# Experts stage of a vision tower kernel: gates applied to the tokens in front of the up projection, spread by DMA, with two experts between changes of TensorE tiling

## The diff under test

The gates of a unit are transposed in f32, written to DRAM and read back by DMA, repeated over 64 partitions for each image: for each group of four experts two transfers of 64 partitions x 2048 f32 (512 KB each). VectorE computes (token + 1) * gate for each expert, three experts ahead, into four buffers. The up projection takes these as input; its weights have had the mean over the channels removed and b1/64 added to each row, so the 1 brings in b1 * gate and the rest of it vanishes. ScalarE makes the relu from PSUM into four buffers. The up projections of two experts, then the down projections of two, follow each other on TensorE. The down projections of even and odd units have banks of their own, and b2 is added by four f32 products. The selection matrices, the three-part bf16 split and the old bias correction are gone.

```diff
-    w.add("mo_b1r", b1_rows.reshape(P, FF).T)
-    w.add("mo_b2r", b2_rows.reshape(P, C))
+    w.add("mo_b2r", np.tile(np.repeat(np.asarray(x["L1_ffn_b2"]), 4, axis=0), (2, 1)))
...
-    GS = 64
-    HID, GB, Y, M = 0, 4, 6, 7
+    GE = 4
+    NGRP = NE // GE
+    HID, Y, GL, M = 0, 4, 6, 7
+    RX = 4
...
+    gx = one("gx", NE * UT)
+    xg = one("xg", RX * UT)
+    hid = one("hid", RX * 2 * UT)
...
+    gates_dram = nc.dram_tensor("mo_gates", (2, 2, NE * UT), F32, kind="Internal").ap()
...
+        def put_gates(g, s):
+            sp.wait_ge(S["gts"], g + 1).then_inc(S["held"], 1)
+            sp.wait_ge(S["xg"], past((g - 1) * NE)).then_inc(S["held"], 1)
+            sp.dma_start(gates_dram[s].rearrange("m (e k) -> (m e k)", e=NE).rearrange("(r k) -> r k", k=P), gts[s]).then_inc(S["gput"], 16)
+
+        def spread_gates(g, s, k):
+            if k == 0:
+                sp.wait_ge(S["gput"], 16 * g + 16).then_inc(S["held"], 1)
+            sp.wait_ge(S["xg"], past((g - 1) * NE + GE * k + GE)).then_inc(S["held"], 1)
+            for m in range(2):
+                src = gates_dram[s, m, GE * k * UT:GE * (k + 1) * UT]
+                sp.dma_start(gx[64 * m:64 * m + 64, GE * k * UT:GE * (k + 1) * UT], src.unsqueeze(0).broadcast_to([64, GE * UT]))\
+                  .then_inc(S[f"gin{k}"], 16)
+
+        put_gates(0, 0)
+        for k in range(NGRP):
+            spread_gates(0, 0, k)
+
+        def body(i, s, first=False, last=False):
+            n = 2 * i + s
+            if not last:
+                put_gates(n + 1, 1 - s)
+                for k in range(NGRP):
+                    spread_gates(n + 1, 1 - s, k)
+            if not first:
+                store(i, 1 - s, n - 1)
+
+        sweep(sp, body)
+        store(NU // 2 - 1, 1, NU - 1)
...
         def turn_gates(g, s):
-            pe.wait_ge(S["gl"], g + 1)
-            pe.wait_ge(S["ha"], past(g - 1))
+            pe.wait_ge(S["g"], g + 1)
+            nc.tensor.transpose(ps[:, GL, P:2 * P], gate[s], K("ident")).then_inc(S["gtp"], 1)
+
+        def output_biases(n, s):
+
+            pe.wait_ge(S["ev"], past(n - 1))
+            pe.wait_ge(S["gts"], n + 1)
             for t in range(QT):
-                m = nc.tensor.transpose(turned(M)[:, P * t:P * t + P], g3[s][:, P * t:P * t + P], ident16[:, :])
-            m.then_inc(S["gtp"], 1)
-
-        def output_biases(n, s):
-
-            pe.wait_ge(S["ev"], n)
-            for k in range(3):
-                mm(ps[:, Y, :], b2p[:, k, :], gts[s], start=(k == 0), stop=False)
-
-        def spread_gate(n, s, e):
-            if e == 0:
-                pe.wait_ge(S["gts"], n + 1)
-            pe.wait_ge(S["gbs"], n * NE + e)
-            for img in range(2):
-                lo = GS * img
-                m = mm(ps[:, GB + img, :], sel[lo:lo + PARTS * NE, P * e:P * e + P], gts[s][lo:lo + PARTS * NE, :], start=True, stop=True)
-            m.then_inc(S["gb"], 1)
+                mm(ps[:, Y + s, P * t:P * t + P], b2m[:, t, :], gts[s], start=(t == 0), stop=False)
 
         def up(n, s, e):
-            if e == 0:
-                pe.wait_ge(S["hs"], n + 1)
             pe.wait_ge(S["rel"], past(n * NE + e - 1))
+            pe.wait_ge(S["xg"], n * NE + e + 1)
+            at = (e % RX) * UT
             for img in range(2):
                 lo = 64 * img
-                m = mm(ps[:, HID + 2 * (e % 2) + img, :], stage[lo:lo + 64, FF * e:FF * e + FF], hs[s][lo:lo + 64, :], start=True, stop=True)
+                m = mm(ps[:, HID + 2 * (e % 2) + img, :], stage[lo:lo + 64, FF * e:FF * e + FF], xg[lo:lo + 64, at:at + UT], start=True, stop=True)
             m.then_inc(S["hid"], 1)
 
         def down(n, s, e):
             pe.wait_ge(S["rel"], n * NE + e + 1)
+            at = (e % RX) * 2 * UT
             for img in range(2):
-                m = mm(ps[64 * img:64 * img + 64, Y, :], w2c[:, C * e:C * e + C], hid[e % 2][:, UT * img:UT * img + UT],
+                m = mm(ps[64 * img:64 * img + 64, Y + s, :], w2c[:, C * e:C * e + C], hid[:, at + UT * img:at + UT * img + UT],
                        start=False, stop=(e == NE - 1))
             m.then_inc(S["y"], 1)
 
...
+        logits(0, 0)
+        pe.wait_ge(S["dg"], 1)
+        for k in range(NE * FF // CH):
+            mm(ps[:, k, :], K("centre"), stage[:, CH * k:CH * k + CH], start=True, stop=False)
+            mm(ps[:, k, :], K("ones")[:, 0:P], diag[:, CH * k:CH * k + CH], start=False, stop=True).then_inc(S["vm"], 1)
+        turn_gates(0, 0)
+        pe.wait_ge(S["vs_"], NE * FF // CH)
         pe.wait_ge(S["w2c"], 1)
-        for k in range(2):
-            m = mm(ps[:, k, :], W("mo_b1r"), w2c[:, CH * k:CH * k + CH], start=True, stop=True)
-        m.then_inc(S["ct"], 1)
-        logits(0, 0)
-        pe.wait_ge(S["id16"], 1)
-        turn_gates(0, 0)
-        pe.wait_ge(S["sel"], 1)
-        spread_gate(0, 0, 0)
-        pe.wait_ge(S["dsel"], 1)
-        up(0, 0, 0)
-        pe.wait_ge(S["b2l"], 1)
+        pe.wait_ge(S["b2m"], 2)
+        for e in range(2):
+            up(0, 0, e)
+
+        def body(i, s, first=False, last=False):
+            n = 2 * i + s
+            o = 1 - s
+            for e in range(0, NE, 2):
+                for k in (e + 2, e + 3):
+                    if k < NE:
+                        up(n, s, k)
+                    elif not last:
+                        up(n + 1, o, k - NE)
+                if e == 0:
+                    output_biases(n, s)
+                down(n, s, e)
+                down(n, s, e + 1)
+                if e == 2 and not last:
+                    logits(n + 1, o)
+                if e == 4 and not first:
+                    turn_sums(n - 1, o)
+                if e == 8 and not last:
+                    turn_gates(n + 1, o)
+                if e == 10 and not first:
+                    turn_tokens(n - 1, o)
+
+        sweep(pe, body)
+        turn_sums(NU - 1, 1)
+        turn_tokens(NU - 1, 1)
...
+        def gates(g, s):
+            act.wait_ge(S["gtp"], g + 1)
+            act.wait_ge(S["gput"], past(16 * g - 16))
+            act.wait_ge(S["y"], past((g - 1) * NE))
+            A(gts[s], ps[:, GL, P:2 * P], ACT.Copy).then_inc(S["gts"], 1)
+
+        def relu(n, s, e):
+            act.wait_ge(S["hid"], n * NE + e + 1)
+            act.wait_ge(S["y"], past(n * NE + e + 1 - RX))
+            at = (e % RX) * 2 * UT
+            b = HID + 2 * (e % 2)
+            A(images(hid[:, at:at + 2 * UT]), ps[:, b:b + 2, :], ACT.Relu).then_inc(S["rel"], 1)
...
+        tokens(0, 0, 0)
+        for k in range(NE * FF // CH):
+            act.wait_ge(S["vm"], k + 1)
+            A(stage[:, CH * k:CH * k + CH], ps[:, k, :], ACT.Copy).then_inc(S["vs_"], 1)
...
+                relu(n, s, e)
                 if e == 3:
                     biased_tokens(n, s)
                 if not first:
-                    if e == 5:
+                    if e == 6:
                         square_sums(n - 1, o)
-                    if e == 7:
+                    if e == 9:
                         rstd(n - 1, o, "va", "ra")
-                    if e == 13:
+                    if e == 14:
                         square(n - 1, o)
-                    if e == 14:
+                    if e == 15:
                         rstd(n - 1, o, "vz", "rz")
                 if not last:
                     if e == 1:
                         tokens(i + s, o, n + 1)
-                    if e == 6:
+                    if e == 7:
                         exp(n + 1, o)
-                    if e == 13:
+                    if e == 10:
                         gates(n + 1, o)
...
-        def gated(n, s, e):
-
-            dve.wait_ge(S["hid"], n * NE + e + 1)
-            dve.wait_ge(S["gbs"], n * NE + e + 1)
-            dve.wait_ge(S["y"], past(n * NE + e - 1))
-            at = HID + 2 * (e % 2)
-            V.scalar_tensor_tensor(images(hid[e % 2]), ps[:, at:at + 2, :], nb1[:, e:e + 1], images(gbs[e % 2]), ALU.max, ALU.mult)\
-             .then_inc(S["rel"], 1)
+            V.tensor_tensor(by_expert(gate[s]), by_tile(g1[s]), by_tile(g2[s]), ALU.add).then_inc(S["g"], 1)
+
+        def gated(n, i, s, e):
+
+            if e % GE == 0:
+                dve.wait_ge(S[f"gin{e // GE}"], 32 * n + 32)
+            if e == 0:
+                dve.wait_ge(S["hs"], n + 1)
+            dve.wait_ge(S["hid"], past(n * NE + e + 1 - RX))
+            at = (e % RX) * UT
+            V.scalar_tensor_tensor(xg[:, at:at + UT], hs[s], 1.0, gx[:, e * UT:(e + 1) * UT], ALU.add, ALU.mult).then_inc(S["xg"], 1)
 
         def residual(f, s):
 
             dve.wait_ge(S["y"], NE * (f + 1))
             dve.wait_ge(S["fat"], past(f))
-            V.tensor_tensor(fs[:, :], ps[:, Y, :], hs[s], ALU.add).then_inc(S["ev"], 1)
+            V.tensor_tensor(fs[:, :], ps[:, Y + s, :], hs[s], ALU.add).then_inc(S["ev"], 1)
...
```

(154 more changed lines are left out.)

18 lines of the change are left out of this document (removed).

## The program it belongs to

```python
def _L1_ffn_ref(x, gate_w, gate_b, w1, b1, w2, b2, gamma, beta):
    gate_logits = x @ gate_w + gate_b                       # 16 experts
    topk_vals, topk_idx = jax.lax.top_k(gate_logits, 2)
    topk_w = jax.nn.softmax(topk_vals, axis=-1)
    h = jax.nn.relu(jnp.einsum('bsh,ehf->bsef', x, w1) + b1)      # 64 -> 128
    expert_out = jnp.einsum('bsef,efh->bseh', h, w2) + b2         # 128 -> 64
    sel = jnp.take_along_axis(expert_out, topk_idx[:, :, :, None], axis=2)
    moe = jnp.sum(topk_w[..., None] * sel, axis=2)
    y = x + moe
    mu = jnp.mean(y, axis=-1, keepdims=True)
    var = jnp.var(y, axis=-1, keepdims=True)
    return (y - mu) / jnp.sqrt(var + EPS) * gamma + beta
# the last stage of the network
h = _layernorm(h + _L1_ffn_ref(h, ...), axis=-1)
```

## The kernel as it stood

| | before |
|---|---|
| time, median of three | 2374.76 us |
| the profiled execution: its own time / its span | 2376.47 us / 2374.7 us |
| TensorE busy, whole span | 2014.5 us (85%) |
| VectorE busy, whole span | 1707.7 us (72%) |
| ScalarE busy, whole span | 1385.4 us (58%) |
| a stretch of 38 us in the experts stage (1990 to 2028) | TensorE 36.93, VectorE 29.02, ScalarE 22.06 us busy; DMA share 0.03, 7 GB/s |
| granted TensorE clock in that stretch | 1.00 of full speed |
| VectorE, gated relu (L1928) | 256 times, mean 1282 ns |
| ScalarE, copy of the spread gate (L1797) | 256 times, mean 1020 ns |

### Profiler output for the unedited kernel

One profiled execution on the slowest core, in us unless ns is written; L12 is line 12 of the kernel. 1 busy time (PEld: TensorE's weight loads), 2 busy tenths in 40 slices (PEclk: granted clock), 3 DMA queues, 4 the chain that ended last, 5 costly groups with the idle time before them and its releaser, 6 DMA issues. The chain is left out here.

```text
span 2374.7 us, 40518 instructions
## 1 busy us (share of the span) xinstructions
PE 2014.5 (85%) x12862; PEld 974.4 (41%) x12862; DVE 1707.7 (72%) x3753; ACT 1385.4 (58%) x2587; POOL 634.7 (27%) x759
## 2 busy tenths in 40 slices
PE   6998888888988888887776778877699999999997
PEld 2333333333335555654444555555322222232222
DVE  2897877877884565557998575576567777777775
ACT  4665545545636777766776656665445555555553
POOL 5997877877950000000000100100000000000000
PEclk9999989999997899988999789987799999999999
DMA  5787866876850000000000100000000000000000
GB/s 197 228 230 212 217 196 195 226 208 191 231 139 1 1 0 0 0 0 1 0 0 0 27 1 0 0 0 0 0 1 5 10 5 9 4 9 4 9 5 14
DMA packets 77256, 152.98 MB, mean 64 GB/s; under 512 B 25680, under 2 KB 27728, under 8 KB 72784
## 3 DMA queue, kind: packets, MB, share of 16 engines
q1 hardware_dynamic: 77136, 151.30, 22.5%
HBM read 138.69 MB, written 12.58 MB: 64 GB/s over the span
## 5 line engine op out<-in xcount | busy, mean ns | idle before, releaser
L1928 DVE SCALAR_TENSOR_TENSOR mo_hid<-psum,mo_nb,mo_gbs 128x1024 f32<-128x1024 f32 x256 | 328.1, 1282 | 138.2 <-ACT mo_gbs L1797 97.1
L1797 ACT ACTIVATE mo_gbs<-psum 128x1024 f32<-128x1024 f32 x256 | 261.1, 1020 | 226.4 <-PE psum L1700 226.4
L257 PE MATMUL psum<-tok_x,tok_wkc 64*64 64x256 f32 x2048 | 284.3, 397 | 60.6 <-DVE tok_zp L704 45.8
L257 PE MATMUL psum<-tok_x,tok_wvc 64*64 64x256 f32 x2048 | 283.5, 397 | 3.8 <-DVE tok_zp L704 3.7
L1715 PE MATMUL psum<-mo_hid,mo_w2c 128*64 128x512 f32 x1024 | 276.6, 618 | 7.4 <-DVE mo_hid L1928 5.3
L1449 POOL TENSOR_TENSOR ho_mr<-ho_vps,ho_tab 128x256 f32<-128x256 f32 x32 | 23.3, 728 | 924.9 <-ACT ho_vps L1398 924.8
L1709 PE MATMUL psum<-mo_hs,mo_stage 64*128 64x512 f32 x1024 | 264.1, 594 | 0.3 <-DVE mo_dsel L1983 0.3
L257 PEld LDWEIGHTS psum<-tok_x,tok_wkc 64*64 64x64 f32 x2048 | 129.7, 135 | 273.0 <-issue 233.2
L689 DVE TENSOR_TENSOR tok_kq<-psum,tok_qs 128x512 f32<-128x512 f32 x256 | 174.6, 682 | 87.6 <-PE psum L257 87.4
L381 POOL TENSOR_TENSOR tok_zh<-tok_zp 128x256 f32<-128x256 f32 x256 | 199.0, 778 | 20.8 <-DVE tok_zp L704 20.5
L1855 POOL TENSOR_TENSOR mo_ya<-mo_ya,weights_sb 128x512 f32<-128x512 f32 x16 | 20.6, 1285 | 638.1 <-DVE mo_ya L1943 638.1
(11 more groups left out here) (299 smaller groups left out, 4323.3 us busy)
## 6 DMA issues: line engine op xcount, KB each, us to landing
tok_wide<-tok_shared SPq DMA_DIRECT2D x256, 256.0 KB, 6.8
tok_x<-x SPq DMA_DIRECT2D x32, 1024.0 KB, 8.2
tok_x<-x SPq DMA_DIRECT2D x64, 512.0 KB, 5.4
tok_shared<-tok_share SPq DMA_DIRECT2D x32, 256.0 KB, 4.2
out<-mo_yb SPq DMA_DIRECT2D x64, 64.0 KB, 1.6
weights_sb<-weights_in SPq DMA_DIRECT2D x1, 1789.0 KB, 8.9
consts_sb<-consts SPq DMA_DIRECT2D x1, 1042.0 KB, 5.1
mo_stage<-experts_up SPq DMA_DIRECT2D x2, 512.0 KB, 6.5
```

Source lines behind the costliest of these rows:

```text
L257: return nc.tensor.matmul(out, lhsT, rhs, start=start, stop=stop, **kw)
L1797: A(images(gbs[e % 2]), ps[:, GB:GB + 2, :], ACT.Copy).then_inc(S["gbs"], 1)
L1928: V.scalar_tensor_tensor(images(hid[e % 2]), ps[:, at:at + 2, :], nb1[:, e:e + 1], images(gbs[e % 2]), ALU.max, ALU.mult)\
```

## Timing with the edit

The edit cost 2.8% of the run time.

The changed kernel takes 2441.86 us (median of four, 2437.12 to 2452.43) against 2375.47 us for the kernel before in the same comparison: a ratio of 1.0285, interval 1.025 to 1.032. It is 66 us slower, against a forecast of 62 us faster. The profiled execution took 2437.12 us with a span of 2435.4 us, 60.7 us above that of before.

The account below looks back on a forecast made before the run. TensorE bounds the expert stage: units fall from 39.6 us to 32.5 of work plus about 2.9 of waits, 35.4, so sixteen save 67 us; setup loses 5. Forecast 2313 us, 8 in 10 between 2280 and 2350.

Parts of the forecast that it names:

- the arrival of the first group against TensorE's need: End of each unit: next unit's first gates ready about 9 us after the gate transpose, TensorE needing them after about 8.8.
- The strongest way to slower: 4 MB of gates per unit arrive late, four experts per 10.5 us; 42 us units, end near 2420 us; slower overall 0.06.
- Removing the gate spread from TensorE: Expert stage on TensorE: dropping the gate spread saves 0.23 us per expert, of 2.19 us from start to start.
- a unit without waits: TensorE's work on 1024 tokens in the expert stage: 29.6 + 2.9 = 32.5 us.
- The output bias in four f32 products: Added to TensorE in each unit: priced like the four f32 transposes at 0.58 us.
- the price of a pair of ups: TensorE, paired experts: second up 0.87 us where tiling stays; two experts 0.95 + 1.01 + 2 x 0.87 = 3.70 us.
- The waits inside the unit: TensorE's idle time per unit: about 2.9 us in all, including 1.4 kept from the old kernel.
- the relu behind the gate copy: ScalarE in each unit: relu 11 stands behind the gate copy, a wait of 0.7 us.
- the fourth product behind the residual: VectorE in each unit: its fourth product stands behind the residual addition, a wait of 0.6 us.
- The setup: Ahead of the first unit: eight more f32 products, 7 us, first gates' trip partly replacing old bias setup; net 5 us lost.

## Review

### Why the prediction was wrong

**The main cause.** The prediction said 2313 us, a gain of 62 us; the kernel took 2441.86 and lost 66. The cause is that the gates of the next unit come back from DRAM about 1.8 us after TensorE wants them, in every unit, and that this small lateness is amplified to 6.4 us. The prediction had put about 0.2 us on it. A unit thus lost 6.35 us and gained 1.80 by the rest of the change, 4.55 net; over 13 steady units that is 59 of the 60.7 us between the two traces. With the gates of four experts loaded only once and used everywhere (an output that is not the network's) a steady unit fell from 44.30 to 37.95 us, and the kernel to 2352.92 us against 2377.46 for the kernel before beside it. With only the gate transpose moved two experts forward, the output kept, the unit fell to 37.33 us and the kernel was 1.4% faster than before: ratio 0.986, interval 0.983 to 0.989.

**The step that failed: the arrival of the first group against TensorE's need.** The prediction added a put of 1.6 us, a group of 6.5 and a product, "about 9 us after the gate transpose", and set it against a need "after about 8.8". The need was nearly right: the last downs ended 9.3 us after the transpose's start. The arrival was not. From the start of the transpose to the put's issue 1.1 us passed, which the sum had left out. The put's landing was seen after 1.8, the group took 7.4 against 6.5 for a weight load of the same size, and the product 0.7: TensorE could start 11.1 us after the transpose began. The difference of two sums of about 9 us was read as almost no wait, and one term left out and one 0.9 too small made it 1.8 us.

**The step that was missing: what stands behind the wait.** The prediction added a late gate as its own lateness and nothing more. VectorE and ScalarE are queues in program order: VectorE's centring stood behind the product that waits for the gates, ScalarE's square behind the centring, relu 15 behind the square, and up 1 needs the bank that relu 15 frees. That made a second pause of 2.05 us. After a pause of 1.82 us, 1.1 us of work and this pause of 2.05, TensorE ran three pairs of products at 1.2 GHz (granted clock 0.52), 2.5 us more; between units 0 and 1, where nothing had to be centred, a single pause of 2.15 us left the clock at 1.00. With only the centring moved ahead of that product, the gates as late as ever, a steady unit fell from 44.30 to 39.66 us, the granted clock rose from 0.93 to 1.00, and the kernel came out level with before: ratio 1.0021, interval 0.9998 to 1.0044.

**Bandwidth as the danger was the wrong rival.** The strongest way to slower was put down to 4 MB a unit arriving late for want of rate. With all transfers running and nobody waiting for them, at 120 GB/s, a steady unit took 37.95 us, the same as with none. What came late was the first group, by its start and its trip, and hardly by the stream: with two transfers alone, the gates loaded once came 6.9 us after the first issue, with six more queued behind them 7.4.

**Removing the gate spread from TensorE: right in kind, too large in size.** The prediction had a unit without waits at 32.5 us. With the gates loaded once the rows give 34.9: eight pairs of downs at 1.87, four pairs of ups that run together at 1.92, four pairs that a wait splits at 1.13 + 1.06, and 3.5 for logits, transposes and output bias. (In the changed kernel the late gates split a fifth pair, which makes 35.2.) Two things were mis-sized. The output bias in four f32 products took 1.08 us and not 0.58: it leaves eight records, where the four transposes that it was priced by leave four. And the price of a pair of ups, 0.95 + 0.87 = 1.82, was too low by 0.1 where the second up follows at once and by 0.37 where it waits. (Four passes of 0.23 are also 0.92 and not 0.87, but the downs, at 1.87 for 1.01 + 0.87, bear the 0.87 out.) A pair of experts is 3.79 us where the ups run together, but 4.06 where up 1 waits for its input or its bank, which is no better than two experts of the old kernel without their gate spread, 2 x (0.95 + 1.01) = 3.92. The Trainium skill, page "TensorEngine Tiling (Array Packing)", section "Key Properties", says that changing the tiling mode drains TensorE. The rows agree in kind: the up that is followed by a down takes 1.06 us, which leaves 0.86 for the up ahead of it, followed by an up (1.92 less 1.06).

**The waits inside the unit were about right in sum, in part by luck.** Besides the 0.2 us for the gates the prediction had 2.7 in all; with the gates loaded once they are 0.57 + 0.62 + 0.56 + 0.44, about 0.33 before up 11 (2.25 us for a pair that takes 1.92) and 0.33 to 0.43 before up 3, together about 2.9. The two that it named were overpriced: the relu behind the gate copy costs 0.44 and not 0.7, the fourth product behind the residual 0.33 to 0.43 and not 0.6. The other 2.1 stand in front of ups 7, 9, 10 and 11, against 1.4 taken over from before. Work and waits make 37.8 us against 37.95 measured. The structure without the late gates is thus worth 1.8 us a unit, and 2.4 with the transpose moved forward, not 4.2; so with the gates loaded once the whole kernel, at 2352.92 us, still missed the forecast of 2313 by 40.

**The setup was mis-sized.** The prediction put the net loss ahead of the first unit at 5 us. From the copy of the first tokens, with which the stage starts, to its first down the loss is 13.9 us: 24.7 before, 38.6 in the changed kernel, and 38.1 to 39.8 in the four variants. The two timelines, before and then changed:

```profile
1704.87 0.63 ACT L1779 ACTIVATE mo_hs<-tokens 128x512 f32<-128x512 f32 x1 [1.58 <-PEq L2073]
1729.59 1.52 PE L1715 MATMUL psum<-mo_hid,mo_w2c 128*64 128x512 f32 x4
```

```profile
1696.59 0.63 ACT L1790 ACTIVATE mo_hs<-tokens 128x512 f32<-128x512 f32 x1 [1.58 <-PEq L2061]
1735.22 1.94 PE L1727 MATMUL psum<-mo_hid,mo_w2c 128*64 128x512 f32 x8
```

About 2 of the 13.9 us are ups of two more experts that the changed kernel makes first (an estimate from 0.95 us for one expert's up before). TensorE stands idle for 10.4 us there until the first gates are in. In the time of the first residual addition the loss shows as only 2.9 us, because in the changed kernel's trace the stage started 8.3 us earlier and the rest of unit 0 was 2.7 us shorter.

### What to carry to other kernels

When a value leaves through DRAM and comes back, add up the whole trip from its producer (copy, issue, landing of the put, landing of the first piece, first use) and compare it with the consumer's need; if the margin is within a microsecond or two, treat it as a stall in every round, or start the trip earlier. Then ask what stands behind the waiting instruction in each in-order engine: work that does not need the late value belongs in front of it. A pause of the matrix engine can be paid twice: here two pauses of about 2 us with 1.1 us of work between them brought the clock down to half for 5.4 us, while single pauses of 1.58 and 2.15 us did not. And time a stage from its own first instruction, where the stages ahead of it scatter by more than the term in question.

### What the runs showed of the hardware

GpSimd's multiplication of 128x512 values took 1284 ns before (median of 16) and 2258 ns after. With the gates loaded once its median was 2259 ns, whether the DMA moved 8 or 120 GB/s, so the DMA is not what slows it. In the changed kernel it overlaps VectorE's products with both inputs in SBUF; before, VectorE's gated relu took one input from PSUM. With the transpose moved forward the multiplication took 1656 ns, and the longest such VectorE product 1773 against a median of 685. The multiplications and the products of the changed kernel (one line's instructions; min/median/max ns):

```profile
L1871 POOL TENSOR_TENSOR mo_ya<-mo_ya,weights_sb x16: 1273/2258/2266, 1791.1 to 2424.2; 128x512 f32<-128x512 f32 x16
```

```profile
L1934 DVE SCALAR_TENSOR_TENSOR mo_xg<-mo_hs,mo_gx x256: 669/684/1772, 1727.3 to 2408.6; 128x512 f32<-128x512 f32 x128
```

The Trainium skill, page "SBUF — State Buffer", section "Who interferes with whom", says that a VectorE instruction with two SBUF inputs contends with a GpSimd instruction that reads SBUF, and that DMA never contends with the engines. These rows agree with both; that the contention is what lengthened the two was not tested apart.
